# Turning the normalised tokens by a transposing DMA, with query products in three fp16 terms

**Profiler page.** How to read it: one execution, slowest core, us unless ns; L and a number is a source line. 1 busy time by engine, 2 the same in 40 slices (tenths; PEclk the granted TensorE clock), 3 DMA queues, 4 the chain that set the end, 5 groups by cost and what they waited for, 6 DMA issues and landing times. The chain is left out here.

```text
span 1344.7 us, 22470 instructions
## 1 busy us (share of the span) xinstructions
PE 1249.8 (93%) x7676; PEld 501.6 (37%) x7676; DVE 851.9 (63%) x1643; ACT 807.1 (60%) x1491; POOL 611.1 (45%) x741
## 2 busy tenths in 40 slices
PE   4799999999999999999999999999999998999997
PEld 1222324333343333433334333323232232567665
DVE  3898876576565655656556465678787787344433
ACT  1277675655556556565565555567767678755554
POOL 7335864645536455353543543336452210653540
PEclk8699999999999999999999999999999999999999
DMA  6543444322413224132251322424335241110000
GB/s 173 139 110 103 119 129 119 91 77 76 104 37 97 71 65 107 61 89 62 61 114 50 84 53 72 104 77 123 107 89 136 72 128 42 34 48 17 26 23 32
DMA packets 103284, 111.63 MB, mean 83 GB/s; under 512 B 19456, under 2 KB 81664, under 8 KB 103168
## 3 DMA queue, kind: packets, MB, share of 16 engines
q1 hardware_dynamic: 90272, 92.32, 27.1%
q10 hardware_dynamic: 12896, 17.84, 4.0%
HBM read 63.21 MB, written 46.66 MB: 82 GB/s over the span
## 5 line engine op out<-in xcount | busy, mean ns | idle before, releaser
L920 DVE TENSOR_REDUCE nmax<-ps 128x1 bf16<-128x512 f32 x1024 | 652.5, 686 | 348.4 <-PE ps L556 346.6
L784 ACT ACTIVATE probs<-ps 128x512 f32<-128x512 f32 x1024 | 551.6, 596 | 407.3 <-PE ps L571 406.7
L585 PE MATMUL ps_o<-probs,v_sb 128*32 128x512 f32 x2048 | 273.3, 604 | 9.8 <-ACT oraw L816 6.1
L556 PE MATMUL ps<-stack 48*128 48x512 f16 x1024 | 217.4, 384 | 13.7 <-ACT q L810 9.0
L689 PE MATMUL ps<-w,hT 128*128 128x256 f16 x1536 | 209.1, 274 | 15.6 <-DVE x_sb L973 12.0
L571 PE MATMUL ps<-stack 49*128 49x512 f16 x1024 | 204.0, 386 | 5.0 <-ACT probs L784 4.4
L671 PE MATMUL ps<-xnTf,w 128*128 128x512 f16 x768 | 187.1, 380 | 4.4 <-ACT probs L784 3.4
L689 PEld LDWEIGHTS ps<-w,hT 128*128 128x128 f16 x1536 | 135.7, 98 | 103.0 <-issue 68.4
L571 PEld LDWEIGHTS ps<-stack 49*128 49x128 f16 x1024 | 49.8, 93 | 328.7 <-issue 154.0
L965 DVE SCALAR_TENSOR_TENSOR hT<-h,up,hT 128x512 f16<-128x512 f32 x64 | 53.6, 838 | 113.9 <-ACT hT L847 113.8
L1230 POOL CAST hT<-h 128x512 f16<-128x512 f32 x64 | 39.2, 612 | 181.4 <-ACT h L839 181.4
(11 more groups left out here) (107 smaller groups left out, 1154.5 us busy)
## 6 DMA issues: line engine op xcount, KB each, us to landing
img<-qhl SPq DMA_DIRECT2D x192, 128.0 KB
stack<-img SPq DMA_DIRECT2D x62, 384.0 KB, 6.0
oscr<-oraw ACTq DMA_DIRECT2D x64, 256.0 KB, 4.0
rbc<-rscr SPq DMA_DIRECT2D x32, 256.0 KB
num<-oscr SPq DMA_DIRECT2D x32, 256.0 KB
cT<-in_ctx SPq DMA_DIRECT2D x15, 512.0 KB, 3.8
x_sb<-in_x SPq DMA_DIRECT2D x8, 512.0 KB, 4.8
out<-x_sb SPq DMA_DIRECT2D x8, 512.0 KB, 2.9
```

The lines of the kernel that those rows point to most:

```text
L556: last = pe.matmul(out_ap, stack[rows, q, qt * P:(qt + 1) * P], stack[rows, k, :], start=True, stop=not masked)
L585: last = pe.matmul(ps_o[32 * j:32 * (j + 1), :], v_sb[:, r % 2, kt * H + (g % TB) * G + j, :], probs[:, n % 3, j, :], start=(kt == 0), sto ...
L784: act.activation(probs[:, e % 3, j, :], ps[:, BANK["e", g, kt, j], :], ACT.Exp, scale=1.0 / DH**0.5).then_inc(kdrained, 1)
L920: dve.tensor_reduce(nmax[:, g % 2, c:c + 1], ps[:, BANK["s", g, qt, pair, a], :], AX_X, ALU.max).then_inc(qdrained, 1)
```

**Starting point.**

- time: 1348.14 us
- profiled execution, its own time: 1346.62 us
- its span: 1344.7 us
- TensorE matmul busy: 1249.8 us (93%)
- VectorE, ScalarE, GpSimd busy: 851.9 (63%), 807.1 (60%), 611.1 us (45%)
- TensorE transposes of tokens (L600): 256 rows, 41.1 us busy, 11.8 us idle before them
- query products (L613, from `xnT`): 128 rows, 63.6 us busy
- ScalarE, end of the transposes (L796, L802): one copy of 128x512 each, about 0.59 us
- GpSimd split of 128x512, cast and subtraction: 0.61 and 1.16 us
- TensorE (L671, tail) waiting for the split L1223: 1.0 us, once
- granted TensorE clock, mean: 0.988 of 2.4 GHz

**Reference program.**

```python
x = x + xattn0(layernorm(x), ctx, ctx, mask)   # q, k, v projections, 16 heads of 16
x = x + ffn0(layernorm(x))                     # router: 4 of 16 blocks of 64 units, relu
x = x + xattn1(layernorm(x), ctx, ctx)
x = x + ffn1(layernorm(x))                     # gelu
```

```python
def xattn(q, k, v):
    qp, kp, vp = q @ w_Q.T + b_Q, k @ w_K.T + b_K, v @ w_V.T + b_V
    scores = einsum('bhqd,bhkd->bhqk', heads(qp), heads(kp)) / sqrt(16)
    return join(softmax(scores) @ heads(vp)) @ w_O.T + b_O
```

**Change tried.** After the first batch of the first layer, GpSimd splits the normalised tokens, scaled by 2048, into fp16 high and low parts (`xh`, token on the partition), and one transposing DMA of the sync queue per batch writes them turned into `xaT` (attention) or `xfT` (feed-forward). The transposes of these batches on TensorE, their copies out of PSUM on ScalarE and the split of the turned tokens on GpSimd are gone. The query weights are scaled by a power of two found from their largest value and split once per layer (`wqh`), and a query product is six fp16 matmuls instead of two fp32 ones; ScalarE undoes the scale with the bias. The first batch of the first layer keeps the path of before.

```diff
-        r = at_step(t, TURN)
-        if r is not None and s in (0, 4):
-            yield ("x", r, s // 4), "act", 0
+        if t == TURN and s in (0, 4):
+            yield ("x", 0, s // 4), "act", 0
...
-        r = ffn_at(t, F_TURN, -1)
-        if r is not None and s in (3, 5):
-            yield ("y", r, s // 4), "act", 0
...
+        xh = sb("xh", [P, TB, 2, D], F16)
+        xaT = sb("xaT", [P, TB, 2, KT, P], F16)
+        wqh = sb("wqh", [P, 2, KT, D], F16)
-        xnTf = sb("xnTf", [P, 2, 2, KT, S], F16)
+        xfT = sb("xfT", [P, 2, TB, 2, KT, P], F16)
...
+            def turn(kind, r):
+
+                i = XI[kind, r]
+                sp.wait_ge(xhlo, i)
+                if kind == "a" and r > 1:
+                    sp.wait_ge(kfilled, KF["p", r - 1, 1, 0] + 1)
+                if kind == "f" and r > 1:
+                    sp.wait_ge(kfilled, KF["h", r - 2, NC - 1] + 1)
+                dst = xaT[:, :, :, :, :] if kind == "a" else xfT[:, r % 2]
+                sp.dma_start(dst.rearrange("p t h k c -> p (t h k) c"), xh[:, :, :, :].rearrange("p t h d -> p (t h d)"),
+                             transpose=True).then_inc(xtd, 16)
...
+                r = at_step(t, TURN)
+                if r is not None and r > 0:
+                    turn("a", r)
+                r = ffn_at(t, F_TURN, -1)
+                if r is not None and r >= B:
+                    turn("f", r)
...
                     sums_in(g // 2)
+                r = ffn_at(t, F_TURN, -1)
+                if r is not None and r < B:
+                    turn("f", r)
                 if t in W_AT:
                     load_w(W_AT.index(t))
+                if t == 2:
+                    load_wq(1)
...
-            def turn(key, kind, r, half_):
-
-                pe.wait_ge(xnd, TB * XI[kind, r] + 2 * half_ + 2)
-                bank = bank_of((key, r, half_))
+            def first_turn(half_):
+
+                pe.wait_ge(xnd, 2 * half_ + 2)
+                bank = bank_of(("x", 0, half_))
...
             def project(r, m, kind):
                 if m == 0 and kind == 0:
-                    pe.wait_ge(wq_in, 16 * (layer_of(r) + 1))
-                    pe.wait_ge(kdrained, KD["x", r, 1] + 1)
+                    if r == 0:
+                        pe.wait_ge(wq_in, 16)
+                        pe.wait_ge(kdrained, KD["x", 0, 1] + 1)
+                    else:
+                        pe.wait_ge(wqlo, layer_of(r) + 1)
+                        pe.wait_ge(xtd, 16 * XI["a", r])
                 if m == 0 and kind == 1:
                     pe.wait_ge(wk_in, 16 * (layer_of(r) + 1))
                     pe.wait_ge(c_in, 16 * (r + 1))
                 bank = bank_of(("p", r, m, kind))
+                if kind == 0 and r > 0:
+                    for i, (a, b, k) in enumerate((a, b, k) for a, b in ((0, 0), (0, 1), (1, 0)) for k in range(KT)):
+                        last = pe.matmul(bank.rearrange("p (t c) -> p t c", t=TB), wqh[:, a, k, m * P:(m + 1) * P],
+                                         xaT[:, :, b, k, :], start=(i == 0), stop=(i == 5))
+                    last.then_inc(kfilled, 1)
+                    return
...
             def logits(r):
                 pe.wait_ge(wlo, 1)
-                pe.wait_ge(xflo, 2 * (r + 1))
+                pe.wait_ge(xtd, 16 * XI["f", r])
                 bank = bank_of(("l", r))
                 for m, (a, b, k) in enumerate((a, b, k) for a, b in ((0, 0), (0, 1), (1, 0)) for k in range(KT)):
-                    last = pe.matmul(bank[0:NB, :], rw[:, a, k, :], xnTf[:, r % 2, b, k, :], start=(m == 0), stop=(m == 5))
+                    last = pe.matmul(bank[0:NB, :].rearrange("p (t c) -> p t c", t=TB), rw[:, a, k, :], xfT[:, r % 2, :, b, k, :], start=(m == 0), stop=(m == 5))
...
             def first_product(r, c):
                 if c == 0:
-                    pe.wait_ge(xflo, 2 * (r + 1))
+                    pe.wait_ge(xtd, 16 * XI["f", r])
...
-            def turned_x(r, half_):
-                act.wait_ge(kfilled, KF["x", r, half_] + 1)
-                if r > 0:
-                    act.wait_ge(kfilled, KF["p", r - 1, 1, 0] + 1)
-                act.copy(xnT[:, :, 2 * half_ * P:(2 * half_ + 2) * P].rearrange("p k (t c) -> p t k c", t=2),
-                         ps[:, BANK["x", r, half_], :].rearrange("p (t k c) -> p t k c", t=2, k=KT)).then_inc(kdrained, 1)
-
-            def turned_xf(r, half_):
-                act.wait_ge(kfilled, KF["y", r, half_] + 1)
-                need(act, xflo, 2 * r + half_, 2 * r + half_)
-                act.activation(xraw[:, :, :].rearrange("p k (t c) -> p t k c", t=2),
-                               ps[:, BANK["y", r, half_], :].rearrange("p (t k c) -> p t k c", t=2, k=KT), ACT.Copy,
-                               scale=X_SCALE).then_inc(kdrained, 1)
+            def turned_x(half_):
+                act.wait_ge(kfilled, KF["x", 0, half_] + 1)
+                act.activation(xnT[:, :, 2 * half_ * P:(2 * half_ + 2) * P].rearrange("p k (t c) -> p t k c", t=2),
+                               ps[:, BANK["x", 0, half_], :].rearrange("p (t k c) -> p t k c", t=2, k=KT), ACT.Copy,
+                               scale=1.0 / X_SCALE).then_inc(kdrained, 1)
...
+                bias = bqk[:, layer_of(r), 2 * m + kind:2 * m + kind + 1]
+                if kind == 0 and r > 0:
+                    if m == 0 and r % B <= 1:
+                        act.wait_ge(scaled, SCALED[layer_of(r)])
+                    act.activation(q32[:, :], ps[:, BANK["p", r, m, kind], :], ACT.Identity, bias=bias,
+                                   scale=down[:, layer_of(r), 4:5]).then_inc(kdrained, 1)
+                else:
+                    act.activation(q32[:, :], ps[:, BANK["p", r, m, kind], :], ACT.Identity, bias=bias).then_inc(kdrained, 1)
...
+                    dve.wait_ge(wq_in, 16 * (k + 1))
+                    dve.tensor_reduce(part_max[:, k, 4:5], wq[:, :, :].rearrange("p k c -> p (k c)"), AX_X, ALU.max,
+                                      apply_absolute_value=True).then_inc(part, 1)
...
+            def query_weights(l):
+                pool.wait_ge(scaled, SCALED[l])
+                if l == 0:
+                    pool.wait_ge(kfilled, KF["p", 0, 1, 0] + 1)
+                else:
+                    pool.wait_ge(kfilled, KF["p", B - 1, 1, 0] + 1)
+                pool.tensor_scalar(wq[:, :, :], wq[:, :, :], up[:, l, 4:5], None, ALU.mult).then_inc(wqup, 1)
+                pool.wait_ge(wqup, l + 1)
+                pool.tensor_copy(wqh[:, 0], wq[:, :, :]).then_inc(wqhi, 1)
+                pool.wait_ge(wqhi, l + 1)
+                pool.tensor_tensor(wqh[:, 1], wq[:, :, :], wqh[:, 0], ALU.subtract).then_inc(wqlo, 1)
...
+                if i == 1:
+                    pool.wait_ge(kfilled, KF["x", 0, 1] + 1)
                 if i > 0:
-                    pool.wait_ge(kfilled, XTURN[i - 1] + 1)
+                    need(pool, xhlo, i - 1, i - 1)
                     before_kind, before_r = XSEQ[i - 1][1]
                     if before_kind == "f" and before_r < B:
                         pool.wait_ge(qfilled, QF["t", before_r] + 1)
                 for tt in range(TB):
                     pool.tensor_scalar(xn[:, tt, :], x_sb[:, rows_of(r) + tt, :], rstd[:, 2, tt:tt + 1], rstd[:, 1, tt:tt + 1],
                                        ALU.add, ALU.mult).then_inc(xnd, 1)
+                if i > 0:
+                    pool.wait_ge(xnd, TB * (i + 1))
+                    need(pool, xtd, 16 * (i - 1), i - 1)
+                    pool.tensor_copy(xh[:, :, 0, :], xn[:, :, :]).then_inc(xhhi, 1)
+                    pool.wait_ge(xhhi, i)
+                    pool.tensor_tensor(xh[:, :, 1, :], xn[:, :, :], xh[:, :, 0, :], ALU.subtract).then_inc(xhlo, 1)
...
-            def token_halves(r, half_):
-                u, cols = 2 * r + half_, slice(2 * half_ * P, (2 * half_ + 2) * P)
-                pool.wait_ge(kdrained, KD["y", r, half_] + 1)
-                need(pool, kfilled, KF["h", r - 2, NC - 1] + 1 if r > 1 else 0, r - 1)
-                pool.tensor_copy(xnTf[:, r % 2, 0, :, cols], xraw[:, :, :]).then_inc(xfhi, 1)
-                pool.wait_ge(xfhi, u + 1)
-                pool.tensor_tensor(xnTf[:, r % 2, 1, :, cols], xraw[:, :, :],
-                                   xnTf[:, r % 2, 0, :, cols], ALU.subtract).then_inc(xflo, 1)
...
+                    if t == 1 and s == 0:
+                        query_weights(0)
+                    if t == TB * B + PROJ - 2 and s == 0:
+                        query_weights(1)
```

More of the change, by code:

```diff
@@ L150, in merged @@
     Y_DONE = {u: x[0] for u, xs in S_AT.items() for x in xs if x[1:] == (NC - 1, TB - 1)}
+    SCALES_AT = (-1, W_AT[0] + 5, W_AT[1] + 5)
     def scales_at(t):
-        return W_AT.index(t - 5) if t - 5 in W_AT else None
+        return SCALES_AT.index(t) if t in SCALES_AT else None
     def narrow(t):
@@ L240, in merged @@
     XI = {key: i for i, (_, key) in enumerate(XSEQ)}
```

(134 more changed lines are left out.)

**Estimate beforehand.** The prediction took TensorE, busy 93% of the span, to bound the kernel nearly everywhere: 1348 - 51.5 (its stream) - 4 (waits) + 5 (tail) + 4 (GpSimd) is about 1301 us, range 1284 to 1335.

**After the run.** Change in run time: +2.1%.

The changed kernel takes 1375.36 us (median of 4 runs, 1375.19 to 1377.86) against 1347.79 us for the kernel before (median of 4 runs): a ratio of 1.0207, 95% interval 1.0192 to 1.0223. It is slower, by about 2%. The profiled execution's span is 1373.5 us (1344.7 before), and the mean granted TensorE clock is 0.967 of 2.4 GHz (0.988 before).

What follows compares the result with a forecast made beforehand.

Steps and rivals of the forecast that it cites:

- costs a few us where hidden splits queue behind it: GpSimd's added split of 1024 columns, about 3.5 us each, new for attention batches; GpSimd 45% busy, so 4 us in the sum.
- the feed-forward batches had this already: GpSimd's split of 1024 columns was taken as existing work in feed-forward batches, and as new only in attention batches.
- TensorE's stream, 51.5 us shorter: On TensorE, 62 of 64 transpose groups go, 33.5 us; thirty query products save 0.60 us each, 18 us.
- 4 us more from the waits ahead of the transposes: TensorE waited 11.8 us ahead of transposes; part of this may come back, entered as 4 us saved.
- The transposing DMA, 6 to 8 us, which fits into 11: Feed-forward, the tightest place: the 512 KB DMA, issued near 335, has 11 us before the logits start at 346.19.
- The start of the tail: The first product already waited for the split there; the new chain would cost some 3 to 6 us, entered as 5.
- The way to the other side: A transposing DMA of 20 us or more stalls logits and tail, some 95 us, ending near 1390 us; slower overall had 0.11.

**Why the prediction was wrong.**

The main cause of the slowdown is the place of the new split in GpSimd's program. It runs 3.2 us right behind the normalisation and ahead of the hidden and query splits that TensorE waits for. With the same two instructions called a few slots later the kernel took 1314.28 us instead of 1375.36; with them alone added to the kernel before, for the attention batches, that one took 1391.33 instead of 1345.94.

*The step that failed: the split "costs a few us where hidden splits queue behind it", entered as 4 us because GpSimd was only 45% busy.* It cost some 73 us: with the splits left out the kernel took 1302.39, the changed one 1375.36. The busy share did not show the queue. The trace of the kernel before shows the slack at that place, and it is nil: the hidden split started at 297.29, as the normalisation ended, and TensorE already waited 0.43 us for it. The 3.2 us put there went into TensorE's wait one for one: it became 3.67 us. The waits for the hidden split rose from 3.5 to 43.5 us, and one for the query split added 8.4.

*The split was counted as new for the attention alone: "the feed-forward batches had this already".* They had the work, but in two halves that came later in GpSimd's program, behind the query and hidden splits. The change moved it in front of them as well. With the attention's split alone called later, the kernel took 1334.48 us; calling the feed-forward's later too took away another 20 us.

*What the sum left out: the clock.* Around 12 of the changed kernel's 14 waits of 2.4 to 8.4 us the granted clock read 0.50, for 3.4 to 10.2 us, and TensorE's rows took nearly twice as long there (1.94 us for 1.06); two waits, of 3.0 and 2.4 us, left it at 1.00. Beyond the first 100 us there were 61.6 us at 0.50 instead of 4.7, which cost at most half the difference: 28 us, an estimate. The Trainium skill's page "TensorE: Matmul & The Clock Gate", section "What's actually happening", has the gate at half or full rate only; the records of this trace hold those two values alone.

*TensorE's stream, 51.5 us shorter, and 4 us more from the waits ahead of the transposes.* The mechanism held, and the size was high: with the splits left out the kernel gained 43.6 us in all. Two groups of transposes gave 1.15 us in a step where nothing else of TensorE's changed (step 45), close to 2 times 0.54, but 0.87 in a run of the tail. A query product gave 0.42 us (step 46), where 0.60 was entered: the fp16 group costs 1.40 us where it stands, while 1.31 was read where another product follows on. No run shows the 4 us by themselves.

*The transposing DMA, 6 to 8 us, which fits into 11.* It fitted, and the price was high: it took 4.5 us, and TensorE never waited for it before the tail. The start of the tail was to cost 3 to 6 us. Its first product waited 3.2 us where it had waited 1.0, and its first twelve rows took 4.14 us instead of 2.76: about 3.5 us more, inside the forecast, but 1.4 of them come from the clock, which the forecast did not have. The way to the other side that the prediction named, a DMA of 20 us or more, did not happen; another one did. The Trainium skill's page "DMA: Bandwidth & Descriptors", section "Latency and other measured facts", gives 261 GB/s for a transposing DMA with a non-contiguous middle dimension and 350 to 400 where the data is contiguous, an estimate of 1.3 to 2.0 us for 512 KB. The trace's 4.5 us, from issue to landing, of which the issue alone takes 2.1 us, are longer, and they decide here.

*What the sum left out as well: the DMA's place in the sync queue.* It waits there for the split, ahead of the attention's sums. With the split called later, one wait of 4.2 us for the query split stayed, in step 10: the sums' reciprocals were done at 157.28 and left at 159.79, behind the transposing DMA, and GpSimd's division, ahead of the query split, waited 2.89 us for the load that followed. The trace points to this, but no run changed the order of that queue.

**What to carry to other kernels.**

Price an instruction added to an engine that is not the bottleneck by what stands behind it in that engine's program, not by its busy share: find the next instruction that the bottleneck waits for, and see in the trace whether it starts as soon as the one ahead of it ends, and whether the bottleneck already waits for it. If both are so, there is no slack, and the addition is paid in full, and here a second time in the clock. In this kernel calling the same work a few slots later turned a loss of 28 us into a gain of about 32.

**What the runs showed of the hardware.**

Each of the 16 waits of TensorE of 3.7 to 3.9 us, eight in the changed kernel and eight in the kernel before with the cast and subtraction added, came with 3.4 to 6.8 us at a granted clock of 0.50; of eight waits of 2.4 to 3.0 us, in the changed kernel and in the one with the attention's split called later, five did. So a wait cost more than itself: eight waits of 29.8 us in total (3.5 before) stood in a kernel that took 45.4 us longer.

A transposing DMA of 512 KB between two places in SBUF took 4.3 to 4.5 us from issue to landing in the median (6.4 at most), somewhat longer than a plain load of 512 KB (3.8 us), and the 31 of them put some 64,500 more packets into the profile (154,752 on their queue against 90,272). TensorE waited for one of them only at the start of the tail.
